# A post-norm attention and RWKV layer on eight cores: the residual moves from POOL to DVE, and the norm weight is applied ahead of the RMS

## The chip, the cores and the metric

The kernel runs on the 8 cores of one Trainium2 chip. Each core works alone on its own 2 of 16 sequences (2048 tokens of 512 channels); nothing is exchanged. The metric is the device time of the slowest core in microseconds. A core has five engines with queues of their own: PE (matmuls), DVE (vector), ACT (scalar, activations), POOL (GpSimd) and SP, which here only issues DMAs. They meet through semaphores.

## What is computed

Attention with linear kernels, then an FFN with token mixing, each followed by a residual and a layer norm. The change lies in the last line of the first block:

```python
def rmsnorm(x, g, eps=RMS_EPS):
    return x * rsqrt(mean(x * x, axis=-1, keepdims=True) + eps) * g

# attention of one sequence: q, k with rmsnorm and rotation, then relu
vk  = einsum('bhlp,bhld->bhpd', vpad, kf)
res = einsum('bhpd,bhld->bhlp', vk, qf)
attn = res[..., :-1] / (res[..., -1:] + EPS_LIN)
out = rmsnorm(attn @ Wout.T + bout, gout)
y = layernorm(x + out)                 # h = x + out is the residual sum

# FFN: mix each token with the one before it
xr = mu_r * y + (1 - mu_r) * y_prev
xk = mu_k * y + (1 - mu_k) * y_prev
r = sigmoid(xr @ W_r.T)
z = layernorm(y + r * (square(relu(xk @ W_k.T)) @ W_v.T))
```

## The kernel before

A core has 16 tiles of 128 tokens. Two of its parts run after one another, with an overlap: the q, k, v part (slots 0 to 15, one tile each) and the FFN part (slots 16 to 32, two slots to a block of two tiles). The attention output of tile n is computed 9 slots after its q, k and v, so that in slots 16 to 24 the last attention tiles run beside the first FFN blocks. In every slot each engine follows an order written out by hand; nothing reorders it. `n = attn_tile(s)` is the tile whose output product runs in slot s (s - 9), `m = tail_tile(s)` the one whose norm and residual run (s - 10).

All matmuls are of fp32 quality from three products of high and low parts. ACT makes the high part (`x_high`, `q_high`, `mixed_high`) and DVE or POOL the low part by subtraction (`q_low` on L1053, `key_low` on L1108, `mixed_low` on L1103 for DVE and L1381 for POOL).

What happens to tile m, with the lines of the profile:

- PE leaves attn @ Wout + bout in the PSUM bank `psum_o` (the bias is put there by ACT, L650, before the product). `o_squares` on ACT (L646) sums its squares and raises `a_so`.
- `o_rms` on POOL (L1330, L1333) makes 1/RMS in a column of `rms` and raises `p_ro`.
- `o_norm` on DVE (L1059) writes `h_sum = psum_o * rms * gain_o` and raises `d_on`. That frees the bank for ACT's next bias (`o_bias`, L650).
- `residual` on POOL (L1339) adds the rows of x, loaded by SP into one of two buffers `x_res`, in place: `h_sum + x_res`, and raises `p_h`.
- `h_stats` on DVE (L1064, L1066) takes mean and variance of `h_sum`; POOL makes 1/std and the shift from them (L1344, L1347, L1352); ACT writes y (`y_write`, L799).
- `y_transpose` on DVE (L1076) transposes 32x32 blocks of the tile two slots later (t = s - 12) into the one buffer `y_blocks`; SP stores it to `y_mid` in DRAM (L315) and loads it back by channels (L333). ACT scales the returned y (`before_part`, L767), DVE mixes (`mixed`, L1096).

Other names of the prediction: L1028 is the first of the four instructions of DVE's `q_denominator`, L1115 and L1119 are `gated` and `z_residual` of the FFN, L1287 is POOL's rotation of q and k, L973 the low parts of FFN weights.

SP loads x_res for tile n only when the residual of tile n - 2 has been added (`need(sp, p_h, n - 1)`). All waits stand in the program in front of the instruction that needs them, and an engine's queue holds at a wait.

Of the kernel before, what the change touches and what calls it, by code (L numbers as in the profile page):

```python
# [51 lines left out]
def postnorm_layer(nc, x, x_T, w_kqv, b_kqv, g_kq, w_out, b_out, g_out, w_ffn, mu_rk,  # L52
# [57 lines left out]
    with ctx:  # L110
# [136 lines left out]
        t_qT, a_qT, d_qT, t_o, a_so = (sem(n) for n in ("t_qT", "a_qT", "d_qT", "t_o", "a_so"))  # L247
        p_mo, p_ro, d_on, p_h, d_st, d_mv = (sem(n) for n in ("p_mo", "p_ro", "d_on", "p_h", "d_st", "d_mv"))
        p_ve, p_is, p_sh, a_yw = sem("p_ve"), sem("p_is"), sem("p_sh"), sem("a_yw")
# [41 lines left out]
        def _(sp):  # L291
# [64 lines left out]
            for s in range(SLOTS):  # L356
                if 0 < s and s + 2 < TILES:
                    load_x(s + 2)
                if s == 1:
                    sp.wait_ge(d_w[WK], KC)  # L360
                    for c in range(KC):
                        sp.dma_start(key_stage[c], mix_weights(1, c)).then_inc(key_in, 16)
                if s == 2:
                    for c in range(KC):
                        sp.dma_start(wo[:, c], w_out[c * P:(c + 1) * P, :]).then_inc(wo_in, 16)
                n = attn_tile(s)
                if n is not None:
                    need(sp, p_h, n - 1)
                    sp.dma_start(x_res[:, n % 2, :], x[n * P:(n + 1) * P, :]).then_inc(res_loaded[n % 2], 16)
                if s == MIX_START - 1:  # L370
                    for t in range(BT):
                        y_return(t)
                if s == TILES - 1:
                    sp.wait_ge(d_qs, REC_AFTER)
                    for c in range(KC):
                        sp.dma_start(rec_stage[c], mix_weights(0, c)).then_inc(rec_in, 16)
                    for c in range(KC):
                        sp.dma_start(val_stage[c], mix_weights(2, c)).then_inc(val_in, 16)
                if within(s - Y_LAG, TILES) is not None:
                    y_leave(s - Y_LAG)  # L380
                if s == MIX_START:
                    for t in range(BT):
                        y_return(BT + t)
                if s == MIX_START + 1:
                    y_return(2 * BT)
                t = within(s - MIX_START - 1, TILES)
                if s > MIX_START and within(s - Y_LAG, TILES) is not None:

                    y_return(s - Y_LAG)
                if t is not None and t < LAST:  # L390
                    store_z(t)
# [237 lines left out]
        def _(act):  # L629
# [47 lines left out]
            def o_bias(n):  # L677

                if n == 0:
                    act.wait_ge(out_in, 4 * 16)  # L680
                    act.wait_ge(d_n, KC)
                need(act, d_on, n)
                bias_ahead(psum_o[:, :], bias_o[:, :], a_po)

# [279 lines left out]
        def _(dve):  # L964
# [90 lines left out]

            def o_norm(n):
                dve.wait_ge(p_ro, n + 1)
                need(dve, a_yw, n - 1)
                nc.vector.scalar_tensor_tensor(out=h_sum[:, n % 2, :], in0=psum_o[:, :], scalar=rms[:, n, SO:SO + 1],  # L1059
                                               in1=gain_o[:, :], op0=ALU.mult, op1=ALU.mult).then_inc(d_on, 1)  # L1060

# [6 lines left out]
            def h_stats(n):  # L1068
                dve.wait_ge(p_h, n + 1)
                row_stats(0, h_sum[:, n % 2, :], n, d_st, d_mv)  # L1070
# [98 lines left out]
            for s in range(1, MIX_START):  # L1169
# [7 lines left out]
                if m is not None:  # L1177
                    o_norm(m)
                k_gain(s)
# [27 lines left out]
            for s in range(MIX_START, SLOTS):  # L1207
                n, m = attn_tile(s), tail_tile(s)
                b, second = mix_slot(s)
                if s == MIX_START:  # L1210
                    for i in range(KC):
                        mixed(0, i)
                    q_low(n)
                    o_norm(m)
                    mixed_low(0, 0)
# [17 lines left out]
                elif not second:  # L1233
                    if m is not None:
                        o_norm(m)
                    gated(BT * b - 1)
# [18 lines left out]
                else:  # L1255
                    if m is not None:
                        o_norm(m)
                    if n is not None:
# [23 lines left out]
        def _(pool):  # L1282
# [52 lines left out]

            def residual(n):
                pool.wait_ge(d_on, n + 1)
                pool.wait_ge(res_loaded[n % 2], 16 * (n // 2) + 16)
                nc.gpsimd.tensor_tensor(h_sum[:, n % 2, :], h_sum[:, n % 2, :], x_res[:, n % 2, :], ALU.add) \  # L1339
                    .then_inc(p_h, 1)  # L1340

            def inverse_std(place, n, have_var, eps_added, inverted):
# [48 lines left out]
            for s in range(MIX_START):  # L1391
# [6 lines left out]
                if m is not None:  # L1398
                    o_rms(m)
                    residual(m)  # L1400
                if s == LAST:
# [8 lines left out]
            for s in range(MIX_START, SLOTS):  # L1410
                m = tail_tile(s)
                b, second = mix_slot(s)
                if s == MIX_START:
# [5 lines left out]
                    q_rotate(TILES - 1)  # L1419
                    residual(m)  # L1420
                    inverse_std(0, m, d_mv, p_ve, p_is)
# [7 lines left out]
                elif not second:  # L1429
                    if not key_mix_ahead(b):  # L1430
                        mixed_low(b, 0)
                        mixed_low(b, 1)
                    if m is not None:
                        residual(m)
                    if b + 1 < BLOCKS:
# [8 lines left out]
                else:  # L1444
# [4 lines left out]
                    if m is not None:  # L1449
                        residual(m)  # L1450
                        inverse_std(0, m, d_mv, p_ve, p_is)
# [63 lines left out]
```

## Time and profile before

| | |
|---|---|
| time, median of 3 runs | 357.76 us (357.65 to 358.16) |
| the profiled execution | 359.95 us |
| span of its slowest core (5) | 358.1 us; the eight cores 354.4 to 358.1 |
| busy | PE 344.4, DVE 270.4, ACT 227.0, POOL 174.0 us |
| POOL's residual, L1339 | 16 times, 22.9 us |
| DVE's L1059 | 16 times, 11.8 us |

PE's busy time counts pipelined matmuls whose ends are modelled. The spans of the cores lie 1% apart; the table and the rows are those of core 5. In an answer in order of time, a number in brackets is the idle time of the engine just before the instruction, and what ended it.

### The profile page before, as it was taken

To read this page: it belongs to the slowest core of one execution; us is meant where nothing else is said; L and a number is where in the kernel's file an instruction comes from. 1 tells how busy PE (TensorE), PEld (TensorE's weight loads), DVE (VectorE), ACT (ScalarE), POOL (GpSimd) and SP (SyncE) were. 2 spreads that over 40 slices of the span, in tenths; PEclk is the share of its full clock that TensorE was granted. 3 is DMA by queue.
4 is the path that set the end of the run, shared out by engine and by line. 5 is a ranking of instruction groups with operands and counts; after the bars stand their busy time and mean duration, and the time that the engine had idled before them with its cause. 6 is when DMAs were issued, how large, how long until landed. Compare 5 with 4: busy or idle time off the path is not lost.

```text
span 358.1 us, 6463 instructions; the slowest of 8 cores (354.4 to 358.1 us)
## 1 busy us (share of the span) xinstructions
PE 344.4 (96%) x2167; PEld 283.1 (79%) x2167; DVE 270.4 (75%) x472; ACT 227.0 (63%) x463; POOL 174.0 (49%) x279
## 2 busy tenths in 40 slices
PE   6999999999999999999999999999999999989992
PEld 4787788788677888888768798898988989878872
DVE  2558766655689879876799999999999686574736
ACT  4775655557664656565679667666677675575741
POOL 2025754444406676557746259375484666133411
PEclk9899999999999999999999999999999999999998
DMA  7997111112202121127603233432543433332012
GB/s 168 319 292 220 31 30 32 31 29 59 60 1 60 45 75 42 48 66 137 211 3 61 57 64 89 101 90 73 117 90 89 104 69 93 88 82 68 32 40 77
DMA packets 54947, 30.84 MB, mean 86 GB/s; under 512 B 35585, under 2 KB 44417, under 8 KB 54914
## 3 DMA queue, kind: packets, MB, share of 16 engines
q1 hardware_dynamic: 54770, 30.29, 32.6%
q8 instruction: 17, 0.28, 0.3%
q14 instruction: 16, 0.13, 0.1%
q10 hardware_dynamic: 144, 0.13, 0.1%
HBM read 22.03 MB, written 8.39 MB: 85 GB/s over the span
## 4 chain that ended last, share of the span: by engine, by line
PE 43%; DVE 26%; issue 9%; DMA 7%; SPq 6%; ACT 4%; POOL 4%; DVEq 0%; POOLq 0%; ACTq 0%
DVE area L1096 4%; PE psum_k L411 4%; PE psum_k L414 4%; PE psum_k L413 4%; DMA y_mid<-y_blocks 4%; PE psum_v L411 4%; PE psum_q L411 4%; PE psum_q L414 4%; PE psum_q L413 4%; DVE stats L1064 4%; PE psum_v L413 3%; PE psum_v L414 3%; SPq L333 3%; DVE q_prod L1028 2%; DVE area_r L1108 2%
## 5 line engine op out<-in xcount | busy, mean ns | idle before, releaser
L1287 POOL TENSOR_TENSOR area<-area 128x256 f32<-128x256 f32 x32 | 24.2, 775 | 49.9 <-DVE area L998 49.9
L1344 POOL TENSOR_SCALAR var_eps<-mean_var 128x1 f32<-128x1 f32 x31 | 11.4, 368 | 66.5 <-DVE mean_var L1066 65.7
L411 PE MATMUL psum_q<-wa_hi,key_hi 128*128 128x256 f32 x128 | 36.9, 288 | 2.0 <-DVE wa_lo L1103 2.0
L411 PE MATMUL psum_v<-wa_hi,area_r 128*128 128x512 f32 (+1 forms) x92 | 36.9, 401 | 0.0
L414 PE MATMUL psum_q<-wa_hi,key_lo 128*128 128x256 f32 x128 | 36.2, 283 | 0.0
L413 PE MATMUL psum_q<-wa_lo,key_hi 128*128 128x256 f32 x128 | 36.2, 283 | 0.0
L413 PE MATMUL psum_v<-wa_lo,area_r 128*128 128x512 f32 (+1 forms) x92 | 35.5, 386 | 0.0
L414 PE MATMUL psum_v<-wa_hi,area_r 128*128 128x512 f32 (+1 forms) x92 | 35.4, 385 | 0.0
L1381 POOL TENSOR_TENSOR wa_lo<-area,wa_hi 128x512 fp32r<-128x512 f32 x16 | 23.1, 1463 | 19.9 <-ACT wa_hi L779 19.9
L1287 POOL TENSOR_TENSOR q_ring<-area 128x256 f32<-128x256 f32 x32 | 23.9, 767 | 15.7 <-DVE area L998 15.7
L767 ACT ACTIVATE area<-area,mu_rest 128x256 f32<-128x256 f32 x56 | 24.5, 500 | 10.4 <-DMA area<-y_mid 10.4
L1096 DVE SCALAR_TENSOR_TENSOR area<-area,mu 128x256 f32<-128x256 f32 x64 | 26.2, 470 | 3.2 <-ACT area L767 3.2
L1339 POOL TENSOR_TENSOR h_sum<-h_sum,x_res 128x512 f32<-128x512 f32 x16 | 22.9, 1434 | 11.0 <-DVE h_sum L1059 10.9
L411 PE MATMUL psum_k<-wa_hi,area_r 128*128 128x512 f32 x64 | 26.0, 406 | 2.2 <-DVE wa_lo L968 2.2
L779 ACT ACTIVATE wa_hi<-area 128x512 fp32r<-128x512 f32 x32 | 19.6, 624 | 12.1 <-DVE area L1096 12.1
L411 PEld LDWEIGHTS psum_q<-wa_hi,key_hi 128*128 128x128 f32 x128 | 24.5, 191 | 3.3 <-issue 2.3
L411 PE MATMUL psum_o<-fold_hi,qT_hi 128*128 128x512 f32 x64 | 25.8, 403 | 0.1
L414 PE MATMUL psum_k<-wa_hi,area_r 128*128 128x512 f32 x64 | 25.6, 401 | 0.0
L413 PE MATMUL psum_k<-wa_lo,area_r 128*128 128x512 f32 x64 | 25.5, 398 | 0.0
L411 PE MATMUL psum_q<-wa_hi,area_r 128*128 128x512 f32 x64 | 25.4, 397 | 0.0
L413 PE MATMUL psum_o<-fold_lo,qT_hi 128*128 128x512 f32 x64 | 25.0, 390 | 0.0
L414 PE MATMUL psum_o<-fold_hi,qT_lo 128*128 128x512 f32 x64 | 25.0, 390 | 0.0
(188 smaller groups left out, 1036.1 us busy)
## 6 DMA issues: line engine op xcount, KB each, us to landing
area<-x_T SPq DMA_DIRECT2D x16, 256.0 KB, 2.7
x_res<-x SPq DMA_DIRECT2D x16, 256.0 KB, 3.3
y_mid<-y_blocks SPq DMA_DIRECT2D x64, 64.0 KB
area<-y_mid SPq DMA_DIRECT2D x64, 64.0 KB, 2.9
out<-area SPq DMA_DIRECT2D x15, 256.0 KB, 2.9
y<-w_kqv SPq DMA_DIRECT2D x8, 256.0 KB, 7.0
y<-w_ffn SPq DMA_DIRECT2D x6, 256.0 KB, 9.3
q_ring<-w_kqv SPq DMA_DIRECT2D x4, 256.0 KB, 8.3
```

Of the source, the lines that this page charges most:

```text
L333: sp.dma_start(yT[:, b % 2, :, first:first + SQ_SIDE], y_mid[t, g].rearrange("j f (c t) -> (j f) c t", t=SQ_SIDE)).then_inc(y_back[b % 2], 16)
L411: nc.tensor.matmul(psum, lhs_hi(c), rhs_hi(c), start=(c == 0 and not onto), stop=False, skip_group_check=onto)
L413: nc.tensor.matmul(psum, lhs_hi(c), rhs_lo(c), start=False, stop=False, skip_group_check=onto)
L414: last = nc.tensor.matmul(psum, lhs_lo(c), rhs_hi(c), start=False, stop=(c == KC - 1), skip_group_check=onto)
L767: nc.scalar.activation((mix_k, mix_r)[i // KC][:, c], yT[:, b % 2, c, 0:BLK], ACT.Copy, scale=mu_rest[:, 1 - i // KC, c:c + 1]).then_inc(a ...
L779: nc.scalar.activation(hi[:, c:c + 2], mix[:, c:c + 2], ACT.Copy).then_inc(a_m, 1)
L1064: nc.vector.bn_stats(stats[:, place, 0, :], src).then_inc(stats_done, 1)
L1096: nc.vector.scalar_tensor_tensor(out=mix, in0=y_part, scalar=mu[:, 1 - i // KC, c:c + 1], in1=rest, op0=ALU.mult, op1=ALU.add).then_inc(d_ ...
L1287: last = nc.gpsimd.tensor_tensor(parts[0][:, :, side], parts[1][:, :, side], parts[2][:, :, 1 - side], ALU.add)
L1339: nc.gpsimd.tensor_tensor(h_sum[:, n % 2, :], h_sum[:, n % 2, :], x_res[:, n % 2, :], ALU.add) \
L1344: nc.gpsimd.tensor_scalar(var_eps[:, place, n:n + 1], mean_var[:, place, n, 1:2], LN_EPS, None, ALU.add).then_inc(eps_added, 1)
L1381: nc.gpsimd.tensor_tensor(xr_lo[:, c], mix_r[:, c], f32(xr_hi[:, c]), ALU.subtract).then_inc(p_ml, 1)
```

## The change

The scaling by 1/RMS and the residual become one instruction of DVE, the weight of the norm is applied before it, and POOL's addition goes. `o_norm` becomes `o_gain`: `h_sum = psum_o * gain_o`, which needs no RMS and waits for ACT's squares instead (they must have read the bank). `h_stats` first runs `h_sum = h_sum * rms + x_res`, and then takes the statistics. ACT's `o_bias` also waits for its own squares, and SP's load of x_res waits for the new instruction's semaphore `d_h` in place of `p_h`.

```diff
@@ sync
-                    need(sp, p_h, n - 1)
+                    need(sp, d_h, n - 1)
                     sp.dma_start(x_res[:, n % 2, :], x[n * P:(n + 1) * P, :]).then_inc(res_loaded[n % 2], 16)
@@ scalar, o_bias
                 need(act, d_on, n)
+                need(act, a_so, n)
                 bias_ahead(psum_o[:, :], bias_o[:, :], a_po)
@@ vector
-            def o_norm(n):
-                dve.wait_ge(p_ro, n + 1)
+            def o_gain(n):
+                dve.wait_ge(a_so, n + 1)
                 need(dve, a_yw, n - 1)
-                nc.vector.scalar_tensor_tensor(out=h_sum[:, n % 2, :], in0=psum_o[:, :], scalar=rms[:, n, SO:SO + 1],
-                                               in1=gain_o[:, :], op0=ALU.mult, op1=ALU.mult).then_inc(d_on, 1)
+                nc.vector.tensor_tensor(h_sum[:, n % 2, :], psum_o[:, :], gain_o[:, :], ALU.mult).then_inc(d_on, 1)
             def h_stats(n):
-                dve.wait_ge(p_h, n + 1)
+                dve.wait_ge(d_on, n + 1)
+                dve.wait_ge(p_ro, n + 1)
+                dve.wait_ge(res_loaded[n % 2], 16 * (n // 2) + 16)
+                nc.vector.scalar_tensor_tensor(out=h_sum[:, n % 2, :], in0=h_sum[:, n % 2, :],
+                                               scalar=rms[:, n, SO:SO + 1], in1=x_res[:, n % 2, :],
+                                               op0=ALU.mult, op1=ALU.add).then_inc(d_h, 1)
+                dve.wait_ge(d_h, n + 1)
                 row_stats(0, h_sum[:, n % 2, :], n, d_st, d_mv)
@@ gpsimd
-            def residual(n):
-                pool.wait_ge(d_on, n + 1)
-                pool.wait_ge(res_loaded[n % 2], 16 * (n // 2) + 16)
-                nc.gpsimd.tensor_tensor(h_sum[:, n % 2, :], h_sum[:, n % 2, :], x_res[:, n % 2, :], ALU.add) \
-                    .then_inc(p_h, 1)
...
-                    residual(m)
```

The calls of `o_norm` become calls of `o_gain` in the same places, and POOL's five calls of `residual` go. PE's order is the same.

DVE in an even FFN slot (18, 20 or 22) before: the low part of the key product (L1108), then the statistics of `h_sum`; in brackets what an instruction waits for.

```order
L1047 SCALAR_TENSOR_TENSOR q_scaled<-q_ring,den 128x512 [waits t_qT,d_rd]
L1108 TENSOR_TENSOR area_r<-area,area_r 128x512 [waits a_us,a_uh]
L1064 BN_STATS stats<-h_sum 128x6 [waits d_mv,p_h]
L1066 BN_AGGR mean_var<-stats 128x2 [waits d_st]
L1108 TENSOR_TENSOR area_r<-area,area_r 128x512 [waits a_us,a_uh]
L1119 TENSOR_TENSOR area<-area,y 128x512 [waits d_z]
```

The same place now, where L1073 is the new instruction, L1048 and L1115 are L1047 and L1108 of before, and L1126 is L1119:

```order
L1048 SCALAR_TENSOR_TENSOR q_scaled<-q_ring,den 128x512 [waits t_qT,d_rd]
L1115 TENSOR_TENSOR area_r<-area,area_r 128x512 [waits a_us,a_uh]
L1073 SCALAR_TENSOR_TENSOR h_sum<-h_sum,rms,x_res 128x512 [waits res_loaded0,p_ro,d_on]
L1064 BN_STATS stats<-h_sum 128x6 [waits d_mv,d_h]
L1066 BN_AGGR mean_var<-stats 128x2 [waits d_st]
L1115 TENSOR_TENSOR area_r<-area,area_r 128x512 [waits a_us,a_uh]
L1126 TENSOR_TENSOR area<-area,y 128x512 [waits d_z]
```

One instruction has come in between L1108 and the statistics, and these wait for DVE itself instead of POOL.

POOL at the end of an even FFN slot before: the low part of the receptance input (L1381), then the residual, the token before the next block, and the RMS of the next tile.

```order
L1381 TENSOR_TENSOR wa_lo<-area,wa_hi 128x2x256 x2
L1339 TENSOR_TENSOR h_sum<-h_sum,x_res 128x512
L1365 COPY area<-area 128x4
L1330 TENSOR_SCALAR mean_sq<-sum_sq 128x1
L1333 TENSOR_TENSOR rms<-mean_sq,half 128x1
```

And now, with all lines one or seven further down:

```order
L1382 TENSOR_TENSOR wa_lo<-area,wa_hi 128x2x256 x2
L1366 COPY area<-area 128x4
L1337 TENSOR_SCALAR mean_sq<-sum_sq 128x1
L1340 TENSOR_TENSOR rms<-mean_sq,half 128x1
L1345 TENSOR_SCALAR var_eps<-mean_var 128x1
```

The addition is gone, and nothing has taken its place.

## Rows read from the trace of the kernel before

**Rows 1.** The page: the span.
```profile
span 358.1 us, 6463 instructions; the slowest of 8 cores (354.4 to 358.1 us)
```
**Rows 2.** DVE in order of time, odd slots (start, us, engine line, output<-inputs).
```profile
221.99 0.71 DVE L1059 SCALAR_TENSOR_TENSOR h_sum<-psum_o,rms,gain_o 128x512 f32<-128x512 f32 x1
...
223.22 1.41 DVE L1028 SCALAR_TENSOR_TENSOR q_prod<-q_ring,k_sum 128x512 f32<-128x512 f32 x1
...
267.79 0.71 DVE L1059 SCALAR_TENSOR_TENSOR h_sum<-psum_o,rms,gain_o 128x512 f32<-128x512 f32 x1
```
**Rows 3.** Busy by stretch: length, PE, PEld, DVE, ACT, POOL, PEclk, DMA, GB/s.
```profile
230.90:242.40 11.50, 11.50 (x77) 10.53 (x76) 11.26 (x20) 7.06 (x14) 7.49 (x11) 1.00 0.49 120
```
**Rows 4.** The chain of waits, slot 24 (start, us, what).
```profile
284.55 1.72 POOL h_sum L1339
...
290.89 0.63 DVE y_blocks L1076
...
293.32 3.08 DMA y_mid<-y_blocks
```
**Rows 5.** PE in order of time: its stops for DVE.
```profile
196.80 0.50 PE L411 MATMUL psum_kv<-wa_hi,area_r 128*128 128x512 f32 x1 [0.39 <-DVE wa_lo L973]
...
315.19 0.36 PE L411 MATMUL psum_q<-wa_hi,key_hi 128*128 128x256 f32 x1 [1.09 <-DVE wa_lo L1103]
```
**Rows 6.** DVE in order of time, slot 20.
```profile
234.20 0.73 DVE L1059 SCALAR_TENSOR_TENSOR h_sum<-psum_o,rms,gain_o 128x512 f32<-128x512 f32 x1
234.85 0.68 DVE L1115 TENSOR_TENSOR area<-psum_v,area 128x512 f32<-128x512 f32 x1
...
236.04 0.68 DVE L1028 SCALAR_TENSOR_TENSOR q_prod<-q_ring,k_sum 128x512 f32<-128x512 f32 x1
...
239.62 1.78 DVE L1108 TENSOR_TENSOR area_r<-area,area_r 128x512 fp32r<-128x512 f32 x1
...
242.15 0.67 DVE L1108 TENSOR_TENSOR area_r<-area,area_r 128x512 fp32r<-128x512 f32 x1
242.73 0.69 DVE L1119 TENSOR_TENSOR area<-area,y 128x512 f32<-128x512 f32 x1
243.46 0.69 DVE L1064 BATCH_NORM_STATS2 stats<-area 128x6 f32<-128x512 f32 x1
```
**Rows 7.** POOL in order of time, slots 19 and 20.
```profile
222.78 1.30 POOL L1339 TENSOR_TENSOR h_sum<-h_sum,x_res 128x512 f32<-128x512 f32 x1
...
236.20 2.95 POOL L1381 TENSOR_TENSOR wa_lo<-area,wa_hi 128x512 fp32r<-128x512 f32 x2 [0.59 <-ACT wa_hi L779]
239.09 1.76 POOL L1339 TENSOR_TENSOR h_sum<-h_sum,x_res 128x512 f32<-128x512 f32 x1
```
**Rows 8.** DVE and PE in order of time, slot 10.
```profile
110.44 0.75 DVE L1059 SCALAR_TENSOR_TENSOR h_sum<-psum_o,rms,gain_o 128x512 f32<-128x512 f32 x1 [0.44 <-POOL rms L1333]
...
115.03 0.68 DVE L1053 TENSOR_TENSOR qT_lo<-psum_t,qT_hi 128x512 fp32r<-128x512 f32 x1
...
115.77 0.50 PE L411 MATMUL psum_o<-fold_hi,qT_hi 128*128 128x512 f32 x1
```
**Rows 9.** DVE and PE in order of time, slot 13.
```profile
150.08 0.68 DVE L1053 TENSOR_TENSOR qT_lo<-psum_t,qT_hi 128x512 fp32r<-128x512 f32 x1
...
151.71 0.39 PE L411 MATMUL psum_o<-fold_hi,qT_hi 128*128 128x512 f32 x1
```
**Rows 10.** DVE in order of time, slot 16.
```profile
182.52 0.75 DVE L1059 SCALAR_TENSOR_TENSOR h_sum<-psum_o,rms,gain_o 128x512 f32<-128x512 f32 x1 [0.75 <-POOL rms L1333]
183.19 2.93 DVE L1103 TENSOR_TENSOR wa_lo<-area,wa_hi 128x512 fp32r<-128x512 f32 x2
```
**Rows 11.** ACT and DVE in order of time, slots 23 and 24.
```profile
266.81 0.59 ACT L753 ACTIVATE qT_hi<-psum_t 128x512 fp32r<-128x512 f32 x1
...
268.42 0.68 DVE L1053 TENSOR_TENSOR qT_lo<-psum_t,qT_hi 128x512 fp32r<-128x512 f32 x1
...
288.30 1.71 ACT L767 ACTIVATE area<-area,mu_rest 128x256 f32<-128x256 f32 x4 [1.01 <-DMA area<-y_mid]
```

More of the change, by code:

```diff
@@ L247, in postnorm_layer @@
         t_qT, a_qT, d_qT, t_o, a_so = (sem(n) for n in ("t_qT", "a_qT", "d_qT", "t_o", "a_so"))
-        p_mo, p_ro, d_on, p_h, d_st, d_mv = (sem(n) for n in ("p_mo", "p_ro", "d_on", "p_h", "d_st", "d_mv"))
+        p_mo, p_ro, d_on, d_h, d_st, d_mv = (sem(n) for n in ("p_mo", "p_ro", "d_on", "d_h", "d_st", "d_mv"))
         p_ve, p_is, p_sh, a_yw = sem("p_ve"), sem("p_is"), sem("p_sh"), sem("a_yw")
@@ L1177, in _ @@
                 if m is not None:
-                    o_norm(m)
+                    o_gain(m)
                 k_gain(s)
@@ L1213, in _ @@
                     q_low(n)
-                    o_norm(m)
+                    o_gain(m)
                     mixed_low(0, 0)
@@ L1234, in _ @@
                     if m is not None:
-                        o_norm(m)
+                        o_gain(m)
                     gated(BT * b - 1)
@@ L1256, in _ @@
                     if m is not None:
-                        o_norm(m)
+                        o_gain(m)
                     if n is not None:
@@ L1419, in _ @@
                     q_rotate(TILES - 1)
-                    residual(m)
                     inverse_std(0, m, d_mv, p_ve, p_is)
@@ L1432, in _ @@
                         mixed_low(b, 1)
-                    if m is not None:
-                        residual(m)
                     if b + 1 < BLOCKS:
@@ L1449, in _ @@
                     if m is not None:
-                        residual(m)
                         inverse_std(0, m, d_mv, p_ve, p_is)
```

## The prediction

> **What bounds the kernel now.** I read the page first, then the busy times by stretch, then the chain of waits, then the instructions in order of time on DVE, POOL, ACT and PE. All times are core 5's, the slowest; its span is 358.1 us [rows 1]. I call the kernel's loop passes slots. In slots 17 to 24 a token tile still leaves the attention part while the FFN part runs; an even slot is the first of a block, an odd one the second, and a block takes 22.9 us: the same DVE line starts at 221.99 and, two blocks later, at 267.79 [rows 2].
>
> In that stage two engines are full at once. In one slot of 11.50 us PE is busy for all of it and DVE for 11.26 [rows 3]. The chain of waits runs through DVE there, takes one long step over POOL's residual in slot 24 (1.72 us at 284.55), goes on over DVE's transposition at 290.89 and leaves DVE with the store of y and its return [rows 4]; four such round trips follow each other. PE first feels them at 315.19: that matmul has waited 1.09 us for DVE's L1103 [rows 5], whose input came back with the second trip. So two things set the end: PE's own rate until 313, and the moment at which DVE reaches the transposition of slot 24. That moment moves the end one for one until the 1.09 us, and a tenth or two that PE needs to get going again, are used up; beyond that, only with PE.
>
> **What the change does to DVE, per tile.** Added: one scalar_tensor_tensor 128x512 from two SBUF tensors. The nearest row is L1119, with two SBUF tensors as well: 0.69 us, and 0.73 from its start at 242.73 to that of the statistics that depend on it [rows 6], which is just the new neighbourhood. A scalar that is read from a column costs some more: L1059 with one takes 0.73, L1115 without one 0.68, both from PSUM [rows 6]. I take 0.73 + 0.04 = 0.77. The bounds are 0.68, L1028 undisturbed [rows 6], and 1.41, the same line where POOL holds it up [rows 2]. Cheaper becomes L1059: a tensor_tensor from PSUM, like L1115, so -0.05. Net +0.72.
>
> Removed: POOL's residual, and with it what it does to DVE. This term decides. In an odd slot POOL runs it from 222.78 for 1.30, to 224.08 [rows 7]; DVE's L1028 starts at 223.22 and takes 1.41 [rows 2], against 0.68 at 236.04 [rows 6]: 0.73 lost. In an even slot POOL runs it from 239.09 to 240.85 [rows 7]; DVE's L1108 starts at 239.62 and takes 1.78, against 0.67 at 242.15 [rows 6]: 1.11 lost. The odd slots 17 to 23 and the even ones 18, 20 and 22 all show their pair. So an odd slot changes by 0.72 - 0.73, about 0, and an even one by 0.72 - 1.11 = -0.39: a block by -0.4. The 16 added instructions and 16 cheaper ones, 11.5 us in sum, are nearly paid by stalls that go. The bounds per block: +1.44 if nothing comes back, and -0.58 if all does and the new instruction takes 0.68 with its 0.04 (0.63 net, twice, minus 1.84).
>
> **The waits that move.** First, DVE no longer waits for POOL's rms ahead of the multiplication that frees the PSUM bank. In slot 10 L1059 starts at 110.44 after 0.44 idle [rows 8]. It will start that much sooner and take 0.05 less; then 0.77 comes in ahead of L1053, which ends 0.2 to 0.3 later, and PE waits for just this at 115.77 [rows 8]. Cost: 0.2 to 0.3, on PE. In slots 11 to 15 L1053 ends at 150.76 (150.08 + 0.68) and PE takes its result at 151.71 [rows 9]: 0.95, of which a handover needs 0.06 (from 115.71 to 115.77) [rows 8]. The 0.77 fits into 0.89, and DVE takes it up afterwards, as it waits for ACT in each of these slots. Cover left: 0.12.
>
> In slot 16 L1059 starts at 182.52 after 0.75 idle for the rms [rows 10]; it starts 0.6 sooner, the bias and PE's product behind it follow, and PE gains 0.4. The two L1103 that come next, 2.93 together [rows 10], lose POOL's residual as a rival and take about 1 less; not the whole excess, since POOL's rotation of q still stands there. After the added 0.77, and after slot 10's delay, DVE is 0.1 ahead. PE's next stop, at 196.80, is for DVE [rows 5], so PE leaves it only 0.1 earlier: the 0.4 is given back there.
>
> **The sum.** DVE is 0.1 ahead in slot 17, 0.5 in slot 18, 0.9 in slot 20 and 1.3 at the end of slot 22. PE is 0.1 ahead and full, so there is a ceiling in odd slots: L1053 needs ACT's copy of PE's transposition. ACT ends it at 267.40 and DVE takes it at 268.42 [rows 11]; DVE can lead by 1.0 + 0.1 and no more. In slot 24, DVE thus starts 1.1 ahead. Its statistics, which waited for POOL's 1.72 step [rows 4], now follow the new instruction, some 0.4 sooner than by the lead alone. But the four L1096 ahead of the transposition read what ACT makes from the returned y from 288.30 on, and ACT waited 1.01 for that DMA [rows 11]. That trip begins with the transposition of slot 23, 1.1 earlier, so ACT starts at 287.2 and ends its four pieces at 288.9; the last L1096 and the transposition follow at once, and the transposition comes 1.4 earlier. The round trips carry this on, and PE, 0.1 ahead at 313, waits 1.3 less. Behind it no distance changes. End: -1.35.
>
> The profiled execution took 359.95 for its span of 358.1; the runs without a profile have a median of 357.76. The step from the one to the other is the same before and after: 357.76 - 1.35 = **356.4**. POOL's own time is worth nothing beyond this, as it is busy for 7.49 of a slot's 11.50 [rows 3]. SP's wait for a free x_res buffer moves from POOL's instruction to DVE's, some 3 us later in slots 10 to 15; nothing of SP's queue is needed before it there, and the data are read a slot later.
>
> **A rule weighed.** The even slots show POOL and DVE taking turns: POOL's residual ends at 240.85 [rows 7], and L1108's 1.78 ends 0.55 after it [rows 6]. The Trainium skill, page "SBUF — State Buffer", section "SBUF: two separate sides", says that a DVE instruction with two SBUF inputs and a GpSimd instruction that reads SBUF share one pair of ports, and that the first keeps it for its whole length. By that the new instruction is itself one that can be shut out, which speaks against the change. The trace agrees on the turn-taking; what the rule would cost here is rival (b).
>
> **Rivals.** (a) *The new step is longer and eats the gain*: chance 0.24, 357.7. With 1.0 for 0.77 a block gains nothing, PE loses 0.1 in each of slots 11 to 15 and 0.2 more in slot 10; of the lead only 0.1 and slot 24's 0.4 are left: -0.5 + 0.5 - 0.1, about 0. The same comes out if the return of y in slot 24 keeps its time. For it: a cover of only 0.12 and a ceiling in each odd slot. Against: no row of this form without POOL beside it is over 0.73.
>
> (b) *The new instruction is shut out, and the kernel is slower*: chance 0.13, 359.9 in full. Place: even slots. POOL's two L1381 run from 236.20 to 239.15 [rows 7]; the new instruction would start at about 240.2. It decides if L1381 ends over 1.0 later against DVE than now, because DVE leads while ACT's copies that feed L1381 stay with PE. Price: up to the 1.11 that L1108 loses now, in slots 18, 20 and 22; an even slot then changes by +0.72, a block by the same, and DVE is some 2.2 late at slot 24: 357.76 + 2.2. Half of it gives 358.9. Against: the copies follow DVE's own L1059 through the bias, so both move together.
>
> (c) *Nothing comes back, slower*: chance 0.10, 364. If L1028 and L1108 stay as long for another reason, a block takes 1.44 more, and slots 16 to 24 some 6.3. Against: both lines are short exactly where POOL's residual isn't beside them.
>
> (d) *More comes back*: chance 0.07, 355.2: the stop at 196.80 shrinks with PE's 0.4 [rows 5], and PE's later ones by as much again.
>
> **How the numbers follow.** The forecast, 356.4, has a chance of 0.46 and a range of its own from 355.7 to 357.0. Under 0.2%, which is 0.7 us, a difference can't be told from none. Faster: 0.46 + 0.07 = 0.53; same: (a), 0.24; slower: (b) and (c), 0.23. The range from 355.2 to 358.9 takes in (a), (d) and half of (b); outside are (c), the other half of (b) and 0.03 below, 0.2 in all.
>
> **What would show it.** L1028 and L1108 under 0.9 us in slots 17 to 23; the new instruction at 0.73 in all of them; DVE idle in odd slots ahead of ACT's copy; the transposition of slot 24 near 289.4; PE's wait at 313 under 0.3; slot 10's stop 0.2 to 0.3 longer and none in slots 11 to 15. The prediction is wrong if those two lines stay long, if the new one shows cases over 1 us, or if the wait at 313 stays at 1.

## The result: slower by 0.45%, and the profile after

The changed kernel takes 359.75 us (median of 8 runs), the kernel before, beside it on the same chip, 357.85. The ratio is 1.0045, with an interval from 1.0029 to 1.0061. The forecast was 356.4, and the range ended at 358.9. In two of the eight runs of the changed kernel and one of the eight before, cores of one die ran at a clearly lower clock (376.9 us or more); the ratios here and below leave such runs out, while the medians are of all runs.

The page of the profiled execution (359.19 us): the span, and the busy times.

```profile
span 357.3 us, 6478 instructions; the slowest of 8 cores (352.3 to 357.3 us)
...
PE 343.6 (96%) x2167; PEld 282.5 (79%) x2167; DVE 274.3 (77%) x488; ACT 227.0 (64%) x463; POOL 152.2 (43%) x263
```

POOL lost 21.8 us of work and DVE gained 3.9, not 11.5 (core 4 after, core 5 before): the relief is there. The slowest core, 4, is hardly better than before (357.7 there), while others are well below. The two profiled executions don't show the loss of 0.45%: that of the kernel before took longer than its runs mostly do, 359.95 against a median of 357.85, and its slowest core, 5, was late from the start (granted clock 0.50 for some 3 us near 12 us, and its stream of matmuls 1.6 us behind the median core's at the first mark of the table). Where gain and loss come from is seen when the span is cut at PE's own progress: the start of its matmuls number 100, 1000, 1200, 1400 and 1900 in order of time, counted from 0, near 28, 147, 175, 211 and 300 us. I worked this out from the traces; each entry is the median of the eight cores in us, with the lowest and highest core in brackets where they differ by more than 0.3.

| stretch | before | after |
|---|---|---|
| 28 to 147, slots up to 12 | 118.65 | 118.86 |
| 147 to 175, to the end of slot 15 | 27.11 (27.1 to 28.2) | 28.96 (27.9 to 30.0) |
| 175 to 211, slots 16 and 17 | 36.01 (35.6 to 36.3) | 35.01 (34.9 to 36.4) |
| 211 to 300, blocks on end | 89.34 | 89.34 |
| 300 to the end | 56.49 (55.2 to 57.5) | 54.04 (53.4 to 57.2) |

The end and slots 16 and 17 gain 3.4 on the median core, the second line loses 1.9, and on a single core it loses up to 2.9. Part of the 3.4 may be the stop taken up again and no gain of the change (experiment 2). The time is that of the slowest of eight.

**The relief.** DVE in order of time, core 4 after (start, us, engine line; L1060, L1029 and L1115 answer to L1059, L1028 and L1108 of before, L1073 is new). The odd slot answers to [rows 2], the even one to [rows 6].

```profile
220.64 0.65 DVE L1060 TENSOR_TENSOR h_sum<-psum_o,gain_o 128x512 f32<-128x512 f32 x1
...
221.81 0.67 DVE L1029 SCALAR_TENSOR_TENSOR q_prod<-q_ring,k_sum 128x512 f32<-128x512 f32 x1
...
238.20 0.68 DVE L1115 TENSOR_TENSOR area_r<-area,area_r 128x512 fp32r<-128x512 f32 x1
238.80 0.74 DVE L1073 SCALAR_TENSOR_TENSOR h_sum<-h_sum,rms,x_res 128x512 f32<-128x512 f32 x1
239.57 0.69 DVE L1064 BATCH_NORM_STATS2 stats<-h_sum 128x6 f32<-128x512 f32 x1
...
240.40 0.67 DVE L1115 TENSOR_TENSOR area_r<-area,area_r 128x512 fp32r<-128x512 f32 x1
```

L1029 takes 0.67 where L1028 took 1.41, the first L1115 0.68 where L1108 took 1.78. L1060 is down from 0.71 to 0.65. The new instruction takes 0.74, and the statistics start 0.77 after it does.

**The loss.** SP's queue in slot 15 on core 7, and ACT behind it, of the kernel before (an x8 is eight issues in a row):

```profile
157.03 0.33 SPq L369 DMA_DIRECT2D x_res<-x  x1
157.48 6.07 SPq L333 DMA_DIRECT2D area<-y_mid  x8
163.60 1.07 SPq L376 DMA_DIRECT2D y<-w_ffn  x2
...
170.84 1.16 ACT L642 ACTIVATE wa_hi<-y 128x512 fp32r<-128x512 f32 x2 [1.36 <-DMA q_ring<-w_ffn]
```

and of the changed one:

```profile
158.87 0.74 DVE L1073 SCALAR_TENSOR_TENSOR h_sum<-h_sum,rms,x_res 128x512 f32<-128x512 f32 x1
...
159.64 0.33 SPq L369 DMA_DIRECT2D x_res<-x  x1
160.10 6.18 SPq L333 DMA_DIRECT2D area<-y_mid  x8
166.33 1.07 SPq L376 DMA_DIRECT2D y<-w_ffn  x2
...
174.43 1.15 ACT L642 ACTIVATE wa_hi<-y 128x512 fp32r<-128x512 f32 x2 [5.17 <-DMA q_ring<-w_ffn]
...
175.97 0.71 ACT L717 ACTIVATE area<-area,rms 128x512 f32<-128x512 f32 x1
...
176.73 0.67 PE L446 MATMUL psum_kv<-area 128*32 128x33 f32 x32 [2.70 <-ACT area L717]
```

The load of x_res for tile 6 (L369) waits for tile 4's residual. That was POOL's, and the load went at 157.03; now it is DVE's L1073, which ends at 159.61, and the load goes at 159.64. Behind it in SP's queue stand the eight returns of y (L333) and the FFN weights (L376), which go out at 166.33 in place of 163.60. ACT converts them (L642), 3.6 later than before, and behind L642 in ACT's queue stand L690 and L717, which make v and k for PE's kv product (L446). PE idles 2.70 there. Before, only cores 0 and 4 had steps over 0.95 between two matmuls at this place (1.32 and 1.40; a step between two matmuls is normally 0.23 here, and 0.32 at L446). After, all eight have: 2.14, 1.02, 2.35, 1.83, 1.71, 2.11, 2.54 and 3.09 on cores 0 to 7.

### The profile page after: what moved, and what is told of

Same layout as the page of the kernel before. It is cut to its first block, busy times and chain, and to the rows that moved or that the text cites. A ratio compares the mean times of both kernels' runs of the same rounds, so it can differ in the third digit from the quotient of the medians.

```text
span 357.3 us, 6478 instructions; the slowest of 8 cores (352.3 to 357.3 us)
## 1 busy us (share of the span) xinstructions
PE 343.6 (96%) x2167; PEld 282.5 (79%) x2167; DVE 274.3 (77%) x488; ACT 227.0 (64%) x463; POOL 152.2 (43%) x263
## 4 chain that ended last, share of the span: by engine, by line
PE 37%; DVE 25%; DMA 12%; SPq 10%; issue 9%; ACT 4%; POOL 2%; DVEq 0%; POOLq 0%; ACTq 0%
DMA y_mid<-y_blocks 6%; SPq L333 5%; PE psum_k L411 4%; PE psum_k L414 3%; PE psum_k L413 3%; PE psum_q L411 3%; PE psum_v L411 3%; PE psum_q L414 3%; PE psum_q L413 3%; DVE area L1103 3%; DVE stats L1064 3%; PE psum_v L413 3%; PE psum_v L414 3%; SPq L315 3%; DMA area<-y_mid 2%
## 5 line engine op out<-in xcount | busy, mean ns | idle before, releaser
L1345 POOL TENSOR_SCALAR var_eps<-mean_var 128x1 f32<-128x1 f32 x31 | 10.0, 324 | 90.8 <-DVE mean_var L1066 90.0
L768 ACT ACTIVATE area<-area,mu_rest 128x256 f32<-128x256 f32 x56 | 24.5, 500 | 10.9 <-DMA area<-y_mid 10.9
L411 PEld LDWEIGHTS psum_q<-wa_hi,key_hi 128*128 128x128 f32 x128 | 24.5, 191 | 3.8 <-issue 2.7
L411 PE MATMUL psum_k<-wa_hi,area_r 128*128 128x512 f32 x64 | 25.4, 397 | 0.9 <-DVE wa_lo L969 0.9
L411 PE MATMUL psum_q<-wa_hi,area_r 128*128 128x512 f32 x64 | 25.4, 397 | 0.0
L413 PE MATMUL psum_o<-fold_lo,qT_hi 128*128 128x512 f32 x64 | 25.1, 391 | 0.0
L411 PE MATMUL psum_k<-wa_hi 128*128 128x512 f32 x64 | 25.0, 390 | 0.0
L413 PE MATMUL psum_k<-wa_lo,wa_hi 128*128 128x512 f32 x64 | 24.9, 390 | 0.0
L414 PE MATMUL psum_k<-wa_hi,area_r 128*128 128x512 f32 x64 | 24.9, 390 | 0.0
```

Of the source, the lines that this page charges most:

```text
L411: nc.tensor.matmul(psum, lhs_hi(c), rhs_hi(c), start=(c == 0 and not onto), stop=False, skip_group_check=onto)
L413: nc.tensor.matmul(psum, lhs_hi(c), rhs_lo(c), start=False, stop=False, skip_group_check=onto)
L414: last = nc.tensor.matmul(psum, lhs_lo(c), rhs_hi(c), start=False, stop=(c == KC - 1), skip_group_check=onto)
L768: nc.scalar.activation((mix_k, mix_r)[i // KC][:, c], yT[:, b % 2, c, 0:BLK], ACT.Copy, scale=mu_rest[:, 1 - i // KC, c:c + 1]).then_inc(a ...
L1345: nc.gpsimd.tensor_scalar(var_eps[:, place, n:n + 1], mean_var[:, place, n, 1:2], LN_EPS, None, ALU.add).then_inc(eps_added, 1)
```

## Experiments

Theory S: the gain is there, but SP's held queue in slot 15 costs more. Rival L: the lead of DVE is lost elsewhere (the added instruction costs DVE's time, or the relief is smaller than the rows say). Every ratio below is against the kernel before on the same chip. Experiments 1 to 8 ran on one chip, where it takes 358.0 (beside 1 to 4) and 357.9 (beside 5 to 8); 9 ran on another, where it takes 359.1.

**1. The changed kernel, with the load behind the weights.** In slot 15 alone:

```diff
-                if n is not None:
+                if n is not None and s != TILES - 1:
                     need(sp, d_h, n - 1)
                     sp.dma_start(x_res[:, n % 2, :], x[n * P:(n + 1) * P, :]).then_inc(res_loaded[n % 2], 16)
...
                         sp.dma_start(val_stage[c], mix_weights(2, c)).then_inc(val_in, 16)
+                    need(sp, d_h, n - 1)
+                    sp.dma_start(x_res[:, n % 2, :], x[n * P:(n + 1) * P, :]).then_inc(res_loaded[n % 2], 16)
```

> The kernel after, with one thing moved on SP: in slot 15 the load of x_res, whose wait for the residual now comes 3 us later, stands behind the returns of y and the eight loads of FFN weights instead of ahead of them. Theory S (the change is slower because that wait holds SP's queue, the FFN weights land later, ACT waits for them in slot 15 and PE with it): PE's stop in slot 15, 1.0 to 3.1 us in the kernel after, falls under 0.4 on every core, and the time to 355.5 us (354.8 to 356.5), ratio to before about 0.993. Rival D (the added DVE instructions cost the time, in the early slots or the FFN slots): the time stays at 359.0 to 360.0, ratio 1.003 to 1.006.

Measured: 357.12 us, ratio 0.9971 (0.996 to 0.9982). The same change of the kernel is now faster than before. That is theory S in direction, but not in full: 355.5 was expected, 356.5 at most. SP's queue and PE in slot 15, core 4:

```profile
154.82 5.56 SPq L333 DMA_DIRECT2D area<-y_mid  x8
160.43 1.59 SPq L376 DMA_DIRECT2D y<-w_ffn  x2
...
174.03 0.46 PE L448 MATMUL psum_kv<-area 128*32 128x33 f32 x32
...
174.96 0.82 ACT L802 ACTIVATE y<-h_sum,shift,inv_std 128x512 f32<-128x512 f32 x1 [1.47 <-POOL shift L1355]
...
177.36 0.17 ACT L729 ACTIVATE kv_sums<-psum_kv 128x4 f32<-128x4 f32 x1
...
177.68 0.63 PE L460 MATMUL psum_k<-ident,kv_diag 128*128 128x128 f32 x4 [0.24 <-ACT kv_sums L729]
```

The kv product (L448 here) no longer waits, on any core. But a smaller stop has come into view behind it: a step of 0.62 instead of 0.23 at 177.68, on all eight. ACT makes kv_sums (L729) behind the writing of y (L802), which waited 1.47 for POOL's shift, and that for DVE's statistics. These are late in slot 15 because the new instruction takes 1.23 there, not 0.74:

```profile
170.91 1.23 DVE L1075 SCALAR_TENSOR_TENSOR h_sum<-h_sum,rms,x_res 128x512 f32<-128x512 f32 x1
172.18 0.69 DVE L1066 BATCH_NORM_STATS2 stats<-h_sum 128x6 f32<-128x512 f32 x1
...
170.47 2.26 POOL L1296 TENSOR_TENSOR area<-area 128x256 f32<-128x256 f32 x2 [1.22 <-DVE area L1001]
```

POOL's rotation of k runs beside it and takes 2.26 instead of its 1.44 in the slots ahead.

**2. The kernel before, with the hold.** Only the wait is added:

```diff
                     need(sp, p_h, n - 1)
+                    if s == TILES - 1:
+                        need(sp, d_st, n - 1)
```

> The kernel before, with one wait added on SP: in slot 15 x_res waits also for DVE's statistics of the same tile (about 162.1 instead of 158.1 us), so SP's queue is held some 3.5 us longer, as in the kernel after; DVE and POOL do what they did before. Theory S: PE's stop in slot 15 grows to 1.5 to 3.5 us on most cores and the time to 359.5 us (358.8 to 360.5), ratio 1.003 to 1.007. Rival D: 357.9, no change.

Measured: 361.45 us, ratio 1.0083 (1.0063 to 1.0103), which is over the range expected. On core 4 the load goes at 158.99 instead of 156.96 (2.8 later against PE, whose stream starts 0.8 sooner in this execution), and PE's step before the kv product is 1.46 to 3.23 on all eight cores, against two cores with 1.3 and 1.4. Nothing else of the change is in this kernel, so the hold by itself is enough for the loss. Here no relief of DVE stands against it. By the cuts of the table above, the median core loses 1.95 up to the end of slot 15, and gets 0.4 back in slots 16 and 17 and 1.3 from 300 on: a PE that comes late may wait less there. So of the 3.4 that these stretches gain in the changed kernel, up to 1.7 may belong to the stop itself.

**3. The kernel before, with the load behind the weights.** The edit of 1, with `p_h`:

```diff
-                if n is not None:
+                if n is not None and s != TILES - 1:
...
+                    need(sp, p_h, n - 1)
+                    sp.dma_start(x_res[:, n % 2, :], x[n * P:(n + 1) * P, :]).then_inc(res_loaded[n % 2], 16)
```

> The kernel before with the same move as in e1. Before, PE stops in slot 15 for 0 to 1.2 us by core, and most of that is taken up again at PE's stop for DVE near 196 us. Theory S: that stop goes on every core and the time becomes 357.3 us (356.7 to 357.9), ratio 0.997 to 1.000; if e1 is over 1 us faster than this, the change itself gains once its hold of SP is gone. Rival D: 357.9, and e1 not faster than this.

Measured: 358.15 us, ratio 1.0002 (0.9993 to 1.0011). The stop of slot 15 is gone here too, and the time is the same, where 357.3 was expected and 357.9 at most. So moving the load is not a gain of its own: 1 against 3, on one chip, is what the change is worth without the hold, 1.0 us (357.12 to 358.15). The hold takes 2.6: from a ratio of 0.9971 to 1.0045.

**4. POOL keeps an addition that nobody needs.** Kernel 1, and in slots 17 to 25, at the places of the old residual, POOL adds two constant tiles into a third that nothing reads any more:

```diff
+            def pool_load(n):
+                pool.wait_ge(t_n, 2 * KC)
+                pool.wait_ge(d_on, n + 1)
+                nc.gpsimd.tensor_tensor(wo[:, 0], bias_o[:, :], gain_o[:, :], ALU.add)
```

> e1, with one useless POOL addition 128x512 in each of slots 17 to 25, where the residual stood, into a spare tile. Theory L (what pays for the new DVE instruction is that POOL's addition no longer shuts DVE out): the DVE instructions beside it take 1.4 and 1.8 us again, a block of DVE 24.3 us against PE's 23.0, and the time is 4 to 6 us over e1, some 360.5. Rival N (no such cost, the stalls had another cause): within 0.5 us of e1.

Measured: 363.73 us, ratio 1.016 (1.0147 to 1.0173), 6.6 us over kernel 1, somewhat more than the 4 to 6 expected. PE's stretch from 211 to 300, at 89.34 or 89.35 in every other kernel, takes 93.14, and the one behind it 58.0 instead of 54.3. DVE and POOL, slots 18 and 19, core 4:

```profile
214.75 1.75 POOL L1348 TENSOR_TENSOR wo<-bias_o,gain_o 128x512 f32<-128x512 f32 x1
...
215.27 1.78 DVE L1117 TENSOR_TENSOR area_r<-area,area_r 128x512 fp32r<-128x512 f32 x1
216.97 0.74 DVE L1075 SCALAR_TENSOR_TENSOR h_sum<-h_sum,rms,x_res 128x512 f32<-128x512 f32 x1
...
222.13 1.30 POOL L1348 TENSOR_TENSOR wo<-bias_o,gain_o 128x512 f32<-128x512 f32 x1
...
222.50 1.48 DVE L1031 SCALAR_TENSOR_TENSOR q_prod<-q_ring,k_sum 128x512 f32<-128x512 f32 x1
```

The 1.78 and 1.48 are back, though the two engines touch no common tile. So it is the engines that get in each other's way, not the data. The Trainium skill, page "SBUF — State Buffer", section "SBUF: two separate sides", has DVE instructions with two SBUF inputs and GpSimd instructions that read SBUF share a pair of ports that the first keeps to its end; the trace agrees, as L1117, 0.68 long by itself, ends 0.55 after POOL's addition (217.05 and 216.50). In the blocks rival L falls: DVE's added work is paid there, and would cost 6 us and more if it weren't.

**5. The statistics ahead of k.** Back to the changed kernel with SP's queue as it was. DVE's order is changed in slots 11 to 15, and in slot 10 `h_stats` goes behind `q_low`:

```diff
                 if m is not None:
                     o_gain(m)
+                if m is not None and m > 0:
+                    h_stats(m)
                 k_gain(s)
                 k_parts(s)
...
                 if m is not None:
                     q_scale(n + 1)
-                    h_stats(m)
                 q_gain(s)
                 if n is not None:
                     q_low(n)
+                if m == 0:
+                    h_stats(m)
```

> The changed kernel with DVE's order alone changed: in slots 11 to 15 the new instruction and the statistics stand right behind the multiplication that frees the PSUM bank, ahead of the work on k; there DVE was idle for 1.0 to 2.0 us in the run with the moved load. In slot 10, where it was not, they stand behind the low part of q. SP's queue is as in the changed kernel. Theory S (the changed kernel loses because SP's queue is held in slot 15 until tile 4's residual is added): the new instruction of slot 14 now ends near 156.0 instead of 159.9, so the hold is gone without touching SP; PE's stop near 173.5 is under 0.8 on every core, the one near 177 (0.6 to 0.7) goes too, and slot 10's stop is back at 0.39. Time 356.9, between 356.2 and 357.5. Rival (the instruction added to DVE in slots 10 to 15 is what costs, wherever it stands): k's low parts come 0.6 later in each slot, PE stops for it 0.2 to 0.5 in slots 11 to 15, and the time is 358.5 to 360.

Measured: 356.97 us, ratio 0.9971 (0.9959 to 0.9982). The hold is gone without touching SP, and so are the stops near 113 and 177; the second way of removing the hold gives the same as the first. A new step of 1.0 appears in slot 11, on all cores:

```profile
118.42 1.90 POOL L1296 TENSOR_TENSOR q_ring<-area 128x256 f32<-128x256 f32 x2
...
120.56 0.55 POOL L1342 TENSOR_TENSOR rms<-mean_sq,half 128x1 f32<-128x1 f32 x1
...
119.64 0.68 DVE L1060 TENSOR_TENSOR h_sum<-psum_o,gain_o 128x512 f32<-128x512 f32 x1
121.21 0.75 DVE L1073 SCALAR_TENSOR_TENSOR h_sum<-h_sum,rms,x_res 128x512 f32<-128x512 f32 x1 [0.90 <-DVE h_sum L1060]
...
122.83 0.67 DVE L992 TENSOR_TENSOR psum_k<-psum_k,area 128x512 f32<-128x512 f32 x1
...
126.67 0.50 PE L411 MATMUL psum_o<-fold_hi,qT_hi 128*128 128x512 f32 x1 [0.63 <-DVE qT_lo L1054]
```

The new instruction waits 0.90 for POOL's 1/RMS (L1342, to 121.11; the bracket names DVE, which had long been done), and the whole chain to `q_low` behind it.

**6. Both.** Kernel 5 with the edit of kernel 1:

```diff
-                if n is not None:
+                if n is not None and s != TILES - 1:
...
+                    need(sp, d_h, n - 1)
+                    sp.dma_start(x_res[:, n % 2, :], x[n * P:(n + 1) * P, :]).then_inc(res_loaded[n % 2], 16)
```

> The run before with SP's load of x_res for tile 6 moved behind the FFN weights as well. Theory S: if the order of DVE removes the hold completely, this adds at most 0.3 us: 356.7 (356.0 to 357.4). Rival (part of the delay of the weights is the transfer of x_res itself and not the wait): 0.5 or more below the run before.

Measured: 357.17 us, ratio 0.9981 (0.9968 to 0.9994). Not distinct from 5. Once the wait is short, it doesn't matter where the load stands: it is the wait that costs, not the transfer.

**7. The new instruction left out.** Kernel 1 without the new instruction; SP's load of x_res waits for the statistics (`d_st`) in place of `d_h`, which nothing raises any more. The result is not that of the layer:

```diff
-                nc.vector.scalar_tensor_tensor(out=h_sum[:, n % 2, :], in0=h_sum[:, n % 2, :],
-                                               scalar=rms[:, n, SO:SO + 1], in1=x_res[:, n % 2, :],
-                                               op0=ALU.mult, op1=ALU.add).then_inc(d_h, 1)
-                dve.wait_ge(d_h, n + 1)
                 row_stats(0, h_sum[:, n % 2, :], n, d_st, d_mv)
```

> The changed kernel with the load moved behind the weights and the new instruction left out: neither the scaling by 1/RMS nor the residual is computed, by any engine, and the statistics are those of psum * gain. It gives the price of the instruction when nothing holds SP. Theory: slot 10's 0.2, the stop near 177 of 0.4 and DVE's lead by slot 24: DVE would lead by 0.77 more per slot, but the copy of ACT caps it, so the end gains 1 us at most; 356.0 (355.4 to 356.6), 1.1 below the run with the instruction. Rival (the ceiling does not bind, DVE sets the pace of slots 16 to 24): 353 or less.

Measured: 355.13 us, ratio 0.9926 (0.9912 to 0.994), 2.0 below kernel 1; expected were 1.1, so it lies just under the range. The stretches give 0.5 to slots 10 to 12, 0.8 to slots 16 and 17, nothing from 211 to 300 (89.34), and take 0.6 back from 300 on; 1.3 of the timed difference isn't in these stretches of one execution. Ahead of ACT's copy of the transposition, DVE now idles 0.54 in slot 19 and 1.28 in slots 21 and 23. So the ceiling binds where it was supposed to, and what lies outside the blocks was put too low.

**8. Only the move.** Kernel 1, but the first multiplication keeps 1/RMS and its wait for POOL, and DVE adds x_res plainly.

```diff
             def o_gain(n):
-                dve.wait_ge(a_so, n + 1)
+                dve.wait_ge(p_ro, n + 1)
...
-                nc.vector.tensor_tensor(h_sum[:, n % 2, :], psum_o[:, :], gain_o[:, :], ALU.mult).then_inc(d_on, 1)
+                nc.vector.scalar_tensor_tensor(out=h_sum[:, n % 2, :], in0=psum_o[:, :], scalar=rms[:, n, SO:SO + 1],
+                                               in1=gain_o[:, :], op0=ALU.mult, op1=ALU.mult).then_inc(d_on, 1)
             def h_stats(n):
-                nc.vector.scalar_tensor_tensor(out=h_sum[:, n % 2, :], in0=h_sum[:, n % 2, :],
-                                               scalar=rms[:, n, SO:SO + 1], in1=x_res[:, n % 2, :],
-                                               op0=ALU.mult, op1=ALU.add).then_inc(d_h, 1)
+                nc.vector.tensor_tensor(h_sum[:, n % 2, :], h_sum[:, n % 2, :], x_res[:, n % 2, :], ALU.add).then_inc(d_h, 1)
```

> Only the move of the addition, with the load behind the weights: the first multiplication keeps 1/RMS and its wait for POOL, and DVE adds x_res by a plain addition. Against the run of the changed kernel with the load moved (357.12) it shows what applying the norm weight first brings. Theory: 0.05 more per slot for the first multiplication, 0.05 less for the addition, and the 0.75 wait for POOL's rms in slot 16 is back, so that PE's stop near 196 is up by 0.1 or less: 357.3 (356.9 to 357.8). Rival (the earlier release of the bank matters in slots 10 to 16): 358.0 or more.

Measured: 357.92 us, ratio 1.0001 (0.9987 to 1.0014). Above the range of 356.9 to 357.8, and nearer to the rival, by which the earlier release of the bank matters. PE's matmul behind `q_low` in slot 10, in kernel 1 and then here:

```profile
114.03 0.50 PE L413 MATMUL psum_o<-fold_hi,qT_hi 128*128 128x512 f32 x1 [0.17 <-DVE qT_lo L1056]
```

```profile
108.40 0.75 DVE L1062 SCALAR_TENSOR_TENSOR h_sum<-psum_o,rms,gain_o 128x512 f32<-128x512 f32 x1 [0.45 <-POOL rms L1341]
...
114.46 0.50 PE L413 MATMUL psum_o<-fold_hi,qT_hi 128*128 128x512 f32 x1 [0.72 <-DVE qT_lo L1056]
```

The step grows from 0.55 to 1.09, and 0.3 more is lost in slots 16 and 17. Without the weight applied first, the move of the addition to DVE brings nothing; with it, 0.8 us, or 1.1 by the ratios.

**9. Ahead of k in two slots only.** The changed kernel with `h_stats` ahead of k in slots 14 and 15, behind `q_low` in slot 10, and in its place in slots 11 to 13.

```diff
+                if m is not None and s >= LAST - 1:
+                    h_stats(m)
                 k_gain(s)
...
+                if m is not None and m > 0 and s < LAST - 1:
                     h_stats(m)
                 q_gain(s)
                 if n is not None:
                     q_low(n)
+                if m == 0:
+                    h_stats(m)
```

> The changed kernel with SP's queue untouched; the new instruction and the statistics stand ahead of the work on k in slots 14 and 15 only, behind the low part of q in slot 10, and where the change put them in slots 11 to 13. With all of slots 11 to 15 ahead of k, PE had a new stop of 1.0 us at 125.1 in slot 11, where the new instruction waited 0.90 for POOL's rms; this version should lose it. Theory: no stop over 0.4 between 104 and 173 on any core, the one near 173.5 and the one near 177 under 0.5, so PE is 0.7 further at 176 than in that run (0.4 to 0.5 further than with the moved load alone): 356.3 us, between 355.6 and 356.9. Rival (the end is set by the round trips of y through DRAM, which give back what PE gains earlier): 357.0, the same as that run.

Measured: 357.51 us on a chip where the kernel before takes 359.1: ratio 0.9959 (0.9945 to 0.9973), or 356.4 on a chip where that one takes 357.85. It has the lowest ratio of all kernels that compute everything, though its interval overlaps those of 1 and 5. No step of PE between 104 and 173 is over 0.38. SP and DVE, core 4:

```profile
156.27 0.33 SPq L369 DMA_DIRECT2D x_res<-x  x1
156.73 6.15 SPq L333 DMA_DIRECT2D area<-y_mid  x8
162.92 1.09 SPq L376 DMA_DIRECT2D y<-w_ffn  x2
...
165.57 0.69 DVE L1060 TENSOR_TENSOR h_sum<-psum_o,gain_o 128x512 f32<-128x512 f32 x1 [0.88 <-ACT squares L646]
166.54 0.75 DVE L1073 SCALAR_TENSOR_TENSOR h_sum<-h_sum,rms,x_res 128x512 f32<-128x512 f32 x1 [0.29 <-POOL rms L1344]
167.33 0.69 DVE L1064 BATCH_NORM_STATS2 stats<-h_sum 128x6 f32<-128x512 f32 x1
...
168.29 0.70 DVE L992 TENSOR_TENSOR psum_k<-psum_k,area 128x512 f32<-128x512 f32 x1
```

The load goes at 156.27, as early as in the kernel before. In slot 15 the new instruction fills time in which DVE would wait for ACT's squares of k, and takes 0.75 again. By its stretches PE reaches matmul 1900 some 0.6 ahead of kernel 1, and in the profiled run gives it back behind it, and more (55.31 against 54.34): the rival had that part right for this execution, the timed ratio lies between the two. As this is another chip and the interval overlaps, a gain over kernel 5 isn't shown.

## Where the prediction was right and where it failed

**The step that failed** is the last sentence of the sum: "SP's wait for a free x_res buffer moves from POOL's instruction to DVE's, some 3 us later in slots 10 to 15; nothing of SP's queue is needed before it there". The 3 us were right (core 4: 156.96 to 159.95; core 7: 157.03 to 159.64). That nothing is needed was true of slots 10 to 14 and false of slot 15, the one slot in which the FFN weights stand behind that wait. ACT waited for them before already, 1.4 on core 7 and up to 3.5 on others, so each later landing went on to ACT in full. I had priced the moved wait by what x_res feeds, not by what is queued behind it. Cost: 2.6 us, by experiments 1 and 5; experiment 2, from the other side, gives 3.0 by its ratio.

**Point by point.**
- The new instruction: 0.77 a step was forecast; 0.73 to 0.76 and a step of 0.77 (238.80 to 239.57) measured, in all slots but 15, where it is 1.23 on every core. The bound of 1.41 had this in it, the sum did not, and a case over 1 us was one of the prediction's own signs of being wrong.
- The relief: L1028 and L1108 under 0.9 in slots 17 to 23. Right, 0.67 and 0.68. The case (c), nothing comes back, was priced at 364, 6.3 over the kernel before; experiment 4, which makes it happen without the hold, took 6.6 more than kernel 1 and gave 363.7.
- Rival (b), the new instruction shut out in even slots, named 359.9, close to the 359.75 measured, but by a mechanism that did not occur: the instruction takes 0.74 in slots 18, 20 and 22 on all cores. That the number fits is chance.
- Slot 10: 0.2 to 0.3 on PE. Right: 118.65 to 118.86, and PE's step 0.38 to 0.55. No stop in slots 11 to 13: right.
- Slot 15: a stop of 0.4 near 177, by way of the statistics, POOL's shift and ACT, was not in the sum. It shows only where the hold is gone and DVE's order is as in the change, in experiments 1, 4 and 8; it is about what kernel 1 misses of the forecast (-1.0 against -1.35).
- Slots 16 and 17: PE's 0.4 was to be given back at 196.80 [rows 5]. It was not: the wait for L973 (0.49 on core 4 before) is gone after, and the stretch is 1.0 shorter (0.5 in experiment 5 against 3). The term was mis-sized by 0.5, in the direction of (d).
- The ceiling in odd slots: right. In slots 19, 21 and 23 DVE takes ACT's copy 0.97, 0.50 and 0.03 us after its end (medians of the cores), where it was 1.20, 1.12 and 0.92 before. So DVE gains some 0.4 in a block, as forecast, and reaches the ceiling in slot 23, with an idle of 0.2 at most. PE's 89.34 us from 211 to 300 stay the same, and do so in 7 too.
- The transposition of slot 24, 1.4 sooner: measured from PE's matmul 1700 it starts at 25.4 before (median of the cores) and at 24.02 after on five cores. On cores 2, 4 and 5 it starts at 25.1 to 25.6: there DVE waits for returned y. The sum had the trip of that y begin 1.1 sooner with the transposition of slot 23. It didn't: by the same measure that transposition is 0.8 sooner, its store goes out behind SP's other work, 0.2 sooner, and the return is issued at 16.9, against 17.0 before. What differs is when its last part lands: at 20.9 to 21.6 on the five cores, at 22.9 to 23.4 on the other three, and at 21.7 to 24.5 before. So DVE's lead is there, but whether a core can use it hangs on a landing that the sum had come sooner of itself; it is luck of the execution which cores get it (in experiment 1 all but core 7, where y lands at 23.4 and the end stays long, 55.2), and what sets the landing is open.

Slot 23 on core 4, before and then after: SP issues the store (L315) 0.03 behind the end of the transposition before, and 0.64 behind it after, as its load of x_res (274.48 to 274.91) is in the way.

```profile
274.83 0.70 DVE L1076 STREAM_TRANSPOSE y_blocks<-y 128x512 f32<-128x512 f32 x1
275.56 2.37 SPq L315 DMA_DIRECT2D y_mid<-y_blocks  x4
...
273.62 0.70 DVE L1083 STREAM_TRANSPOSE y_blocks<-y 128x512 f32<-128x512 f32 x1
274.96 2.34 SPq L315 DMA_DIRECT2D y_mid<-y_blocks  x4
```

Slot 24, core 0 and then core 4, after:

```profile
287.02 1.64 DVE L1103 SCALAR_TENSOR_TENSOR area<-area,mu 128x256 f32<-128x256 f32 x4
288.58 0.70 DVE L1083 STREAM_TRANSPOSE y_blocks<-y 128x512 f32<-128x512 f32 x1
```

```profile
288.26 1.69 DVE L1103 SCALAR_TENSOR_TENSOR area<-area,mu 128x256 f32<-128x256 f32 x4 [1.43 <-ACT area L768]
289.86 0.70 DVE L1083 STREAM_TRANSPOSE y_blocks<-y 128x512 f32<-128x512 f32 x1
```

- PE's wait at 313 under 0.3: the step is 0.23 on six cores, and 1.18 and 0.74 on cores 4 and 5. Before, it was 1.48 on core 5, from which the forecast was read, 1.73 on core 4, and 0.23 to 1.03 on the others, so that one core's wait stood for all. The end was -1.35 in the forecast; the stretch from 300 gives -2.45 on the median core and -1.8 on the mean. On core 4, which sets this execution's time, it gives nearly nothing. "The same comes out if the return of y in slot 24 keeps its time" stood among the reasons of rival (a), and on three of eight cores it came true.

**One core decides.** Over the six runs that the ratio rests on, the mean of all cores' spans is 355.4 and the mean of the slowest 357.6, 2.2 apart. The kernel before has 355.1 and 356.2, 1.1 apart (19 runs beside experiments 1 to 4), kernel 1 has 354.0 and 355.1. The runs are of different sets; taken together, the hold costs the average core 1.4, and the time of the chip 2.6, since it hits the cores unequally. ACT's L642 starts at 172.04 on core 1 and at 174.43 on core 7, with issue times 0.7 apart; why the weights land so unequally stays open.

## What to carry to other kernels

When a wait moves from one engine's instruction to another's, look at the queue that waits, slot by slot, and ask what stands behind the wait there; one slot that differs from the rest is enough. A DMA that frees nothing soon belongs behind those whose data are needed first. And taking a two-input instruction from POOL can pay for one added to a full DVE, if it ran beside DVE's two-input ones; the added one wants a place in which DVE would wait anyway and POOL is still.

## What was not expected of the hardware

A long stop of PE costs more than itself. Core 7 after, PE by stretch (length, busy and count, granted clock, DMA share, GB/s):

```profile
175.00:177.00 2.00, 0.27 (x20) 0.94 0.61 217
177.00:179.00 2.00, 2.00 (x34) 0.50 0.62 167
179.00:181.00 2.00, 2.00 (x7) 0.71 0.15 50
```

After the idle step of 3.09 the granted clock is 0.50, the level of 1.2 GHz, for 3.4 us (the three rows lack 0.12, 1.00 and 0.58 us of full clock, 1.7 in sum, at half level), and the stretch from 175 to 211 takes 36.4 instead of 35.0: 1.4 us on top. In experiment 2 the same happened on core 5 after 3.23 and on core 3 after 2.11, and not on core 0 after 3.08. So the length of the stop alone does not tell whether it comes. It shows over the runs as well: of the 48 spans of the changed kernel, the 15 with a mean clock of 0.993 or less average 357.1 us, the other 33 354.7; before, 5 of 152 spans have such a clock. Where in those runs the clock fell isn't recorded.

An addition on POOL that nothing needs cost the whole kernel 6.6 us, about half of its own time, nine times 1.3 to 1.8 us.
